# The second layer's gathered tiles, 6 and 7 in turn, in loops over eight pairs, with the last sums on three engines

## The chip, the cores and the metric

One Trainium2 chip; the kernel runs on 1 of its cores. The metric is the time of one launch in device microseconds, as the median of several runs. PE is the engine that multiplies matrices (PEld its loading of weights), DVE, ACT and POOL are the vector, scalar and GpSimd engines, and SP's queue issues most DMAs.

## The reference

A graph network with 12,500 nodes of 32 features and 200,000 edges (`src`, `dst`, sorted by `dst`), in two layers. Each adds to `x` a sum over the edges that end in a node:

```python
h = relu(layernorm(x))
# layer 1: a message per edge from h[src], 4 edge values and an MLP of 32 edge features
x = x + segment_sum(message(h[src], sh, mlp(edge_feat)), dst) + self_interaction(h)
h = relu(layernorm(x))
# layer 2
x = x + (1 + eps) * h + segment_sum(h[src], dst)
```

## The kernel before

Edges are worked in tiles of 128, 8 tiles a group, 2 groups a pair; there are 98 pairs. Nodes lie 98 to a partition (`SLOTS`). Layer 1 takes the first two thirds of the time and isn't touched. In its shadow it also prepares a part of layer 2: for 4 of each pair's tiles (`PRE`) the count matrices described below are made and written to `pre_table` in HBM.

Layer 2 needs, for each edge, the row `h[src]` added to node `dst`. The rows are held as three bf16 parts (`SPLIT` = 96 columns). The 16 tiles of a pair go two ways:

- 6 tiles (`GATHERED`) are gathered: POOL issues one indirect DMA a tile (L558) from `table_2` in HBM into `z_split[u]` (u is the pair's parity), DVE makes one-hot matrices (L1460), and PE multiplies them (`window_sums`, L789) into a window of 128 nodes. DVE adds the window to `acc_sb` (L1492).
- 10 tiles (`CTILES`) are counted. For a counted tile, a matrix says how often the node (partition p, slot s) sends to each of 12 target nodes (`SPAN`): 128 partitions by 98x12 columns. DVE makes two comparisons (`keyed`, L1476 and L1478), PE three matmuls of 396 columns (L973), and ACT copies the counts from PSUM to `counts[u]` (L738). 4 of the 10 are those prepared in layer 1: `pre_in` on SP loads them (1188 KB, L450). The other 6 are made online. Then, during the next pair, `counted_sums` runs 98 matmuls, one a slot: weights `h_split[:, s, :]` (96 columns), moving `counts[:, :, s, :]` (10 x 12 = 120 columns), all accumulated in `last_bank` (L940). ACT copies the sum out (`counted_out`, L720), PE transposes it (`turned`, L952), ACT copies again (L727), PE multiplies it into a window of 128 nodes (`counted_window`, L958), and DVE adds that (L1498).

The order of each engine is written out by hand. A pair is 6 steps k = 0 to 5. In step k PE makes the counts of online tile k, then, from k = 1, a fifth of the 98 sums of the pair before; `turned` stands at the end of step 1, and the gathered products with `counted_window` at the end of step 2 (`WINDOWS_AT`). DVE keys two tiles ahead, makes the one-hots in its steps 0 and 1 and adds in step 4. Pairs 0 and 1 have no prepared tiles, so 10 steps each. Pairs 0 to 3 are written out on PE, ACT and DVE, the other 94 run in loops whose body is 2 pairs, 47 turns of it.

Buffers that tie engines: two PSUM buffers for the counts, each to be copied by ACT before PE's second next tile; `z_split[u]` and `idx[u]`, two each. POOL gathers pair i after the window of pair i-2 (`s_win`) and after its indices have landed. SP's order in the loop is `idx_in` of a later pair, then `pre_in` of this one; `idx_in` waits for the gathers that used its buffer, `pre_in` for PE's end of the pair before.

The end: `acc_sb` is turned to node-major in 7 chunks of up to 15 slots (`parts_to_node_major`, L810), two PSUM buffers; per chunk DVE sums the three parts in three reductions of 5 slots (L1374) and adds them to `x_nm` (L1380), and SP writes it out (L465).

## Time and profile before

| what | us |
|---|---|
| median of 3 runs (lowest, highest) | 3054.37 (3053.5, 3057.95) |
| the profiled execution | 3057.07 |
| its span in the profile | 3055.3 |
| busy in it: PE, DVE, ACT, POOL | 2512.1, 2621.1, 2465.5, 2162.6 |
| layer 2 on PE, from its first matmul to the last output's issue | 2113.75 to 3053.2 |

The profile is one execution. Its views used here are the page (totals and slices), groups of instructions by line, busy time in given stretches, the timeline of one engine, and the DMA queues of a stretch. Times in a timeline count from the span's start; a row of it may merge several instructions in a row. The end of a matmul is modelled and matmuls overlap, so the pace of PE is read from start to start.

### The profile page before, as it was taken

Reading aid. Unit: us, or ns where it says so; the run is one execution under the profiler, and the core shown is the slowest. Engines: PE = TensorE matmul, PEld = TensorE weight load, DVE = VectorE, ACT = ScalarE, POOL = GpSimd, SP = SyncE. Lnnn points to the kernel's source line nnn. Section 1 sums busy time; section 2 is a strip of 40 time slices with the busy share of each in tenths; the row PEclk is TensorE's granted clock in tenths of the full one; section 3 lists DMA queues with packets and bytes.
Section 4 is the critical chain, followed back from the end, with each engine's and each line's share of the span. In section 5 each row is a group of like instructions: output and inputs, shape, how many; then the busy total and the mean of one; then the engine's idle time right before and its main releaser. Section 6 shows DMA issues by size and latency. Waiting matters only on the chain.

```text
span 3055.3 us, 82088 instructions
## 1 busy us (share of the span) xinstructions
PE 2512.1 (82%) x21529; PEld 1907.1 (62%) x21530; DVE 2621.1 (86%) x5050; ACT 2465.5 (81%) x5717; POOL 2162.6 (71%) x2188
## 2 busy tenths in 40 slices
PE   5777777777777777877777777775999999999999
PEld 3555555555555555555555555553888888888887
DVE  7999999999999999999999999997666666666665
ACT  4688888888888888888888888884877777777774
POOL 7677777777777777777777777774666666666663
PEclk8899999999999999999999999996999999999998
DMA  3223222322332333233233323222444444444443
GB/s 105 57 75 92 90 83 84 91 89 78 92 91 78 89 91 91 76 91 92 74 93 90 88 78 91 81 86 75 145 144 146 158 144 146 158 144 148 156 144 109
DMA packets 199337, 315.47 MB, mean 103 GB/s; under 512 B 112351, under 2 KB 172960, under 8 KB 174368
## 3 DMA queue, kind: packets, MB, share of 16 engines
q1 hardware_dynamic: 130434, 274.78, 25.7%
q0 software_dynamic: 68864, 40.21, 8.1%
q8 instruction: 19, 0.31, 0.0%
q14 instruction: 20, 0.16, 0.0%
HBM read 192.39 MB, written 122.41 MB: 103 GB/s over the span
## 4 chain that ended last, share of the span: by engine, by line
PE 39%; POOL 21%; issue 17%; DVE 9%; ACT 6%; DMA 6%; DVEq 1%; SPq 0%; ACTq 0%; POOLq 0%
POOL z_split L508 21%; PE last_bank L940 15%; PE banks L973 10%; PE banks L880 8%; DMA z_split<-table,idx 4%; ACT space_keys L628 3%; DVE space_edges L1246 3%; ACT space_nodes L738 2%; PE banks L852 2%; DVE space_edges L1239 2%; DMA idx<-in_src 1%; PE win_bank L789 1%; PE banks L864 1%; PE win_bank L958 1%; DVE h_split L1343 1%
## 5 line engine op out<-in xcount | busy, mean ns | idle before, releaser
L508 POOL DMA_INDIRECT z_split<-table,idx x1564 | 1518.1, 971 | 515.1 <-issue 477.0
L880 PE MATMUL banks<-w_sb,space_edges 128*128 128x256 f32 x3136 | 788.0, 396 | 303.7 <-DVE space_edges L1246 299.1
L880 PEld LDWEIGHTS banks<-w_sb,space_edges 128*128 128x128 f32 x3136 | 597.0, 197 | 461.8 <-ACT space_edges L604 185.6
L558 POOL DMA_INDIRECT z_split<-table,idx x588 | 601.1, 1022 | 298.2 <-DMA idx<-in_src_gathered 143.5
L789 PE MATMUL win_bank<-onehot,space_keys 128*32 128x128 f32 x3128 | 378.7, 274 | 153.2 <-DVE space_keys L1278 153.0
L613 ACT ACTIVATE space_edges<-neg_iota,neg_loc 128x128 f32<-128x128 f32 x1564 | 476.5, 394 | 0.7 <-DVE fallback_rows L1137 0.7
L789 PEld LDWEIGHTS win_bank<-onehot,space_keys 128*32 128x32 f32 x3128 | 326.2, 110 | 230.4 <-DVE acc_sb L1196 223.7
L1257 DVE TENSOR_REDUCE space_keys<-space_edges 128x256 f32<-128x2048 f32 x196 | 444.7, 2269 | 0.0
L640 ACT ACTIVATE space_nodes<-banks 128x396 bf16<-128x396 f32 x576 | 284.7, 494 | 197.7 <-PE banks L864 193.1
L738 ACT ACTIVATE space_edges<-banks 128x1188 bf16<-128x1188 f32 x298 | 341.2, 1163 | 118.5 <-PE banks L973 118.5
L973 PE MATMUL banks<-space_keys,is_part 128*128 128x396 bf16 x1788 | 387.6, 334 | 33.7 <-DVE space_keys L1478 17.9
L738 ACT ACTIVATE space_nodes<-banks 128x1188 bf16<-128x1188 f32 x298 | 340.9, 1163 | 92.2 <-PE banks L973 92.2
L1239 DVE TENSOR_TENSOR space_edges<-banks,space_keys 128x768 f32<-128x768 f32 x391 | 371.2, 949 | 43.0 <-ACT space_keys L628 41.8
L628 ACT ACTIVATE space_keys<-z_split,sh 128x24 f32<-128x24 f32 x1564 | 341.8, 303 | 78.7 <-DMA z_split<-table,idx 77.7
L1476 DVE TENSOR_SCALAR is_part<-iota_part,src_part 128x128 bf16<-128x128 f16 x598 | 171.0, 286 | 225.4 <-PE banks L973 194.7
L1478 DVE TENSOR_SCALAR space_keys<-iota_key,key 128x1188 bf16<-128x1188 f16 x598 | 332.5, 556 | 0.2 <-issue 0.2
L940 PEld LDWEIGHTS last_bank<-space_edges,h_split 128*96 128x96 bf16 x4802 | 288.8, 122 | 29.3
L940 PEld LDWEIGHTS last_bank<-space_nodes,h_split 128*96 128x96 bf16 x4802 | 287.5, 122 | 28.8 <-ACT space_nodes L738 0.6
L940 PE MATMUL last_bank<-space_edges,h_split 128*96 128x120 bf16 x4802 | 294.4, 214 | 0.0
L940 PE MATMUL last_bank<-space_nodes,h_split 128*96 128x120 bf16 x4802 | 293.2, 214 | 0.4 <-ACT counted_t L720 0.4
L640 ACT ACTIVATE space_nodes<-last_bank 128x396 bf16<-128x396 f32 x576 | 284.6, 494 | 0.0
L604 ACT ACTIVATE space_edges<-banks,b_sb 64x512 f32<-64x512 f32 x392 | 265.3, 677 | 13.1 <-PE banks L852 6.6
(140 smaller groups left out, 3185.8 us busy)
## 6 DMA issues: line engine op xcount, KB each, us to landing
pre_table<-space_nodes SPq DMA_DIRECT2D x96, 1188.0 KB
space_edges<-pre_table SPq DMA_DIRECT2D x48, 1188.0 KB
space_nodes<-pre_table SPq DMA_DIRECT2D x48, 1188.0 KB
z_split<-table,idx POOLq DMA_INDIRECT x2152
space_keys<-in_edge_t SPq DMA_DIRECT2D x196, 128.0 KB
idx<-in_src SPq DMA_DIRECT2D x196, 4.0 KB
sh<-in_sh SPq DMA_DIRECT2D x196, 16.0 KB
table<-h_split SPq DMA_DIRECT2D x5, 384.0 KB, 2.3
```

The lines of the kernel that those rows point to most:

```text
L508: pool.indirect_dma_start(out=z[j][:, t, :], out_offset=None, in_=table_dram, in_offset=bass.IndirectOffsetOnAxis(ap=idx[j][:, t:t + 1], a ...
L558: pool.indirect_dma_start(out=z_split[u][:, t, :], out_offset=None, in_=table_2, in_offset=bass.IndirectOffsetOnAxis(ap=idx[u][:, t:t + 1] ...
L613: act.activation(distance[:, t, :], neg_iota[:, :], ACT.Abs, scale=-1.0, bias=neg_loc[:, bass.ds(g * TILES + t, 1)]).then_inc(s_distance, 1)
L628: act.activation(z_v[:, t // 4, :, t % 4, :], z[j][:, t, 0:3 * MUL].rearrange("p (m i) -> p m i", m=3), ACT.Copy, scale=sh_sb[j][:, t, 0:1 ...
L640: act.activation(staged[u][:, t, b * BANK_KEYS:(b + 1) * BANK_KEYS], pre_ps[(ROUNDS * u + r) % 2], ACT.Copy).then_inc(s_pre_staged, 1)
L738: act.activation(counts[u][:, t, :, :].rearrange("p (b s) n -> p b (s n)", b=3), counts_ps[(online_before(i if isinstance(i, int) else FIR ...
L789: mm = pe.matmul(win_ps[rows_of[k], :], rows[:, t, :], onehot[:, t, :], start=(t == 0), stop=(t == tiles - 1))
L880: mm = pe.matmul(w_ps[q][:, t, :], hid[q][:, t * P:(t + 1) * P], w2_sb[:, :], start=True, stop=True)
L940: mm = pe.matmul(counted_ps.rearrange("d (t n) -> d t n", n=SPAN), h_split[:, s, :], counts[1 - u][:, :, s, :], start=(s == 0), stop=(s == ...
L973: mm = pe.matmul(counts_ps[(phase + k) % 2][:, b, 0:BANK_KEYS], is_part[b4][:, :], is_key[b4][:, b * BANK_KEYS:(b + 1) * BANK_KEYS], start ...
L1239: dve.tensor_tensor(prod_bc[q][:, :, 0:3, :, :].rearrange("p t m o i -> p m t (o i)"), w[:, :, 192:256].unsqueeze(1).broadcast_to([P, 3, 4 ...
L1257: dve.tensor_reduce(sm[:, :, :, :].rearrange("p t c o -> p (t c o)"), products_bc[:, 0:1024 * halves].rearrange("p (n i) -> p n i", i=MUL) ...
```

## The change

- Even pairs gather 6 tiles as before (`FEW`), odd pairs 7 (`GATHERS`). An odd pair so has 9 counted tiles: 4 prepared, 5 online (pair 1: 9 online). Its steps are 5, and the sums over its counts, which run during the even pair after it, move 108 columns, not 120. Tile 0 of the odd pairs' counted arrays is skipped (`SKIP`).
- The gathered products stand in the last step but two (`windows_at`): step 3 of 6 in even pairs, step 2 of 5 in odd ones, step 7 of 10 in pair 0 and 6 of 9 in pair 1. `turned`, ACT's copy of it and DVE's additions move with them.
- 10 pairs are written out (`PEELED`), and the loops of PE, ACT and DVE have a body of 8 pairs (`UNROLL`), 11 turns of it. The loops of POOL and SP keep their body of 2 pairs.
- At the end the third reduction of each of the 6 full chunks goes: ACT copies those 5 slots' parts from PSUM to `parts_sb`, and POOL adds the three parts to `x_nm`, one after the other. DVE keeps two reductions and a shorter addition. PE's transposes into a buffer also wait for ACT's copy, the output's DMA for POOL's additions.

```diff
 OUT_CHUNKS = -(-SLOTS // OUT_CHUNK)
+SHARED = SLOTS // OUT_CHUNK
...
-GATHERED = 6
-CTILES = 2 * TILES - GATHERED
+FEW, GATHERED = 6, 7
+CTILES = 2 * TILES - FEW
 SPREAD = CTILES * SPAN
 FAR_COL, ANY_COL, BASE_COL, LO_COL = 2, 6, 7, 8
 ROW = LO_COL + CTILES + CTILES % 2
 
 PRE = 4
 FIRST_PRE = 2
-ONLINE = CTILES - PRE
 SPOTS = (2, 2, 2, 2, 2, 2)
 ROUNDS = 3 * PRE
 KEYED = 4
 AHEAD = 2
-WINDOWS_AT = ONLINE // 2 - 1
-ADD_AT = WINDOWS_AT + 2
-TURN_AT = WINDOWS_AT - 1
-HALVES = [(0, GATHERED // 2), (GATHERED // 2, GATHERED)]
+GATHERS = (FEW, GATHERED)
+SKIP = [n - FEW for n in GATHERS]
+ONLINE = [CTILES - PRE - n for n in SKIP]
+WHOLE = [CTILES - n for n in SKIP]
+PEELED, UNROLL = 10, 8
 
 
 def message_tiles(g):
     return LAST_TILES if isinstance(g, int) and g == LAST else TILES
 
 
-def online_tiles(i):
-    return range(CTILES) if isinstance(i, int) and i < FIRST_PRE else range(PRE, CTILES)
-
-
-def online_before(i):
+def online_tiles(i, u):
+    return range(SKIP[u] if isinstance(i, int) and i < FIRST_PRE else SKIP[u] + PRE, CTILES)
+
+
+def online_before(i, half, u):
     if isinstance(i, int) and i < FIRST_PRE:
-        return CTILES * i
-    return ONLINE * i + FIRST_PRE * PRE
-
-
-def piece(i, k):
-    steps = len(online_tiles(i)) - 1
+        return WHOLE[0] * u
+    return sum(ONLINE) * half + (sum(WHOLE) - sum(ONLINE) + ONLINE[0] * u)
+
+
+def phase_of(i):
+    return online_before(i, i // 2, i % 2)
+
+
+def windows_at(i, u):
+    return len(online_tiles(i, u)) - 3
+
+
+def piece(i, u, k):
+    steps = len(online_tiles(i, u)) - 1
     return range(SLOTS * (k - 1) // steps, SLOTS * k // steps)
...
-        counted_t = sb("counted_t", [SPLIT, SPREAD])
+        counted_t = [sb(f"counted_t{u}", [SPLIT, SPREAD]) for u in range(2)]
...
+        parts_sb = [oh[:, :, :].rearrange("p t n -> p (t n)")[:, 512:512 + BANK_SLOTS * SPLIT]
+                    .rearrange("p (s r d) -> p s r d", r=PARTS, d=D) for oh in onehot]
...
-                sp.wait_ge(s_z[1][u], 16 * GATHERED * gathers)
+                sp.wait_ge(s_z[1][u], 16 * GATHERS[u] * gathers)
...
+                if c < SHARED:
+                    sp.wait_ge(s_parts_add, PARTS * (c + 1))
...
+            pool.memset(counted_t[1][:, 0:SKIP[1] * SPAN], 0.0).then_inc(s_zero, 1)
...
-                for t in range(GATHERED):
+                for t in range(GATHERS[u]):
...
+            for c in range(SHARED):
+                a = c * OUT_CHUNK + 2 * BANK_SLOTS
+                nodes = x_nm[:, a:a + BANK_SLOTS, :]
+                pool.wait_ge(s_parts, c + 1)
+                for n in range(PARTS):
+                    if n:
+                        pool.wait_ge(s_parts_add, PARTS * c + n)
+                    pool.tensor_tensor(nodes, nodes, parts_sb[c % 2][:, :, n, :], ALU.add)\
+                        .then_inc(s_parts_add, 1)
...
-            for i in range(1, 4):
-                counts_out(i, i % 2)
-            with act.Fori(2, PAIRS // 2) as n:
-                for u in range(2):
-                    counts_out(2 * n + u, u)
+            for i in range(1, PEELED):
+                counts_out(i, i // 2, i % 2, phase_of(i))
+            with act.Fori(0, (PAIRS - PEELED) // UNROLL) as n:
+                for m in range(PEELED, PEELED + UNROLL):
+                    counts_out(UNROLL * n + m, UNROLL // 2 * n + m // 2, m % 2, phase_of(m))
             for u in range(2):
-                counted_out(PAIRS + u)
+                counted_out(PAIRS + u, u)
                 turned_out(PAIRS + u, u)
+            for c in range(SHARED):
+                act.wait_ge(s_nm[1], c + 1)
+                if c >= 2:
+                    act.wait_ge(s_parts_add, PARTS * (c - 1))
+                act.activation(parts_sb[c % 2].rearrange("p s r d -> p (s r d)"),
+                               counts_ps[c % 2][:, 2, 0:BANK_SLOTS * SPLIT], ACT.Copy).then_inc(s_parts, 1)
...
+                        pe.wait_ge(s_parts, c - 1)
...
+                skip = SKIP[1 - u]
+                for s in piece(i, u, k):
+                    mm = pe.matmul(counted_ps[:, skip * SPAN:].rearrange("d (t n) -> d t n", n=SPAN),
+                                   h_split[:, s, :], counts[1 - u][:, skip:, s, :],
                                    start=(s == 0), stop=(s == SLOTS - 1))
...
-                    if k == TURN_AT and (not isinstance(i, int) or i >= 2):
-                        turned(i)
-                    if k == WINDOWS_AT:
-                        pe.wait_ge(s_z[1][u], 16 * GATHERED * (n + 1))
-                        pe.wait_ge(s_onehot[1], len(HALVES) * (i + 1))
+                        counted_sums(i, half, u, k)
+                    if k == windows - 1 and (not isinstance(i, int) or i >= 2):
+                        turned(i, u)
+                    if k == windows:
+                        pe.wait_ge(s_z[1][u], 16 * GATHERS[u] * (half + 1))
...
-            for i in range(4):
-                second_layer(i, i // 2, i % 2)
-            with pe.Fori(2, PAIRS // 2) as n:
-                for u in range(2):
-                    second_layer(2 * n + u, n, u)
-            for k in range(1, ONLINE):
-                counted_sums(PAIRS, 0, k)
-            turned(PAIRS)
+            for i in range(PEELED):
+                second_layer(i, i // 2, i % 2, phase_of(i))
+            with pe.Fori(0, (PAIRS - PEELED) // UNROLL) as n:
+                for m in range(PEELED, PEELED + UNROLL):
+                    second_layer(UNROLL * n + m, UNROLL // 2 * n + m // 2, m % 2, phase_of(m))
+            for k in range(1, ONLINE[0]):
...
-                    a, b = c * OUT_CHUNK, min((c + 1) * OUT_CHUNK, SLOTS)
+                    a, b = c * OUT_CHUNK, min(c * OUT_CHUNK + 2 * BANK_SLOTS, SLOTS)
...
-                a, b = HALVES[q]
+                a, b = GATHERS[u] * q // 2, GATHERS[u] * (q + 1) // 2
...
-                    if t == ADD_AT:
+                    if t == windows + 2:
...
+            for i in range(PEELED):
+                second_layer(i, i // 2, i % 2, phase_of(i))
+            with dve.Fori(0, (PAIRS - PEELED) // UNROLL) as n:
+                for m in range(PEELED, PEELED + UNROLL):
+                    second_layer(UNROLL * n + m, UNROLL // 2 * n + m // 2, m % 2, phase_of(m))
...
-    def counted(a):
-
-        return a.reshape(PAIRS, 2 * TILES, P)[:, GATHERED:].transpose(2, 0, 1).reshape(P, PAIRS * CTILES)
+    def counted(a, none):
+
+        tiles = a.reshape(PAIRS, 2 * TILES, P)[:, FEW:].copy()
+        if none is not None:
+            tiles[1::2, 0:SKIP[1]] = none
+        return tiles.transpose(2, 0, 1).reshape(P, PAIRS * CTILES)
```

## Rows read from the trace of the kernel before

**Rows 1.** The page: PE's busy tenths in 40 slices, and its granted clock

```profile
PE   5777777777777777877777777775999999999999
...
PEclk8899999999999999999999999996999999999998
```

**Rows 2.** Stretches: length; busy of PE, PEld, DVE, ACT, POOL; PEclk; DMA share; GB/s

```profile
2146.05:3025.25 879.20, 865.54 (x12003) 744.20 (x12001) 578.67 (x1630) 681.31 (x769) 577.57 (x565) 1.00 0.46 149
2164.41:2173.46 9.05, 9.05 (x126) 7.75 (x126) 6.16 (x18) 7.13 (x9) 5.88 (x8) 1.00 0.49 156
2604.28:2613.27 8.99, 8.99 (x126) 7.76 (x126) 5.55 (x17) 6.76 (x8) 6.18 (x8) 1.00 0.47 152
2613.27:2622.64 9.37, 9.06 (x127) 7.75 (x126) 6.63 (x18) 7.43 (x10) 6.08 (x7) 1.00 0.45 146
```

**Rows 3.** Timeline of PE in a pair of the loop: start, us, instructions

```profile
2604.28 1.18 PE L973 MATMUL banks<-space_keys,is_part 128*128 128x396 bf16 x6 [0.30 <-ACT space_nodes L738]
...
2607.96 0.49 PE L789 MATMUL win_bank<-onehot,z_split 128*96 128x128 bf16 x6
...
2611.62 0.66 PE L973 MATMUL banks<-space_keys,is_part 128*128 128x396 bf16 x3
2612.13 1.22 PE L940 MATMUL last_bank<-space_nodes,h_split 128*96 128x120 bf16 x20
```

**Rows 4.** Timeline of PE at the end: the last pair's 98 sums

```profile
3025.85 5.36 PE L940 MATMUL last_bank<-space_nodes,h_split 128*96 128x120 bf16 x98 [0.45 <-ACT counted_t L720]
3031.05 0.25 PE L952 MATMUL win_bank<-identity,counted_t 96*120 96x96 f32 x1
```

**Rows 5.** Timeline of ACT, around the start of the next pair

```profile
2613.98 2.21 ACT L738 ACTIVATE space_nodes<-banks 128x1188 bf16<-128x1188 f32 x2 [0.33 <-PE banks L973]
```

**Rows 6.** Timeline of PE in pair 0

```profile
2125.29 0.88 PE L789 MATMUL win_bank<-onehot,z_split 128*96 128x128 bf16 x6 [7.80 <-DMA z_split<-table,idx]
2125.96 2.19 PE L973 MATMUL banks<-space_keys,is_part 128*128 128x396 bf16 x6
...
2133.48 1.72 PE L973 MATMUL banks<-space_keys,is_part 128*128 128x396 bf16 x6 [0.29 <-ACT space_edges L738]
```

**Rows 7.** DMA queues, 2125 to 2185 us, written-out pairs: packets, MB, share of 16

```profile
q8 instruction: 7, 0.11, 0.8%
```

**Rows 8.** All DMA queues that moved anything, 2185 to 2980 us, in the loop

```profile
q1 hardware_dynamic: 25016, 105.73, 38.0%
q0 software_dynamic: 16704, 12.86, 8.1%
```

**Rows 9.** The gathers' line: POOL's idle time before one, by releaser: us, times

```profile
  DMA idx<-in_src_gathered: 143.5, 91
  issue: 138.4, 451
```

**Rows 10.** Gathers and additions of POOL, by form: busy us, mean ns

```profile
L558 POOL DMA_INDIRECT z_split<-table,idx x588 | 601.1, 1022 | 298.2 <-DMA idx<-in_src_gathered 143.5 <-issue 138.4 <-PE win_bank L789 13.7
...
L527 POOL TENSOR_TENSOR space_nodes<-space_nodes,h_split 128x512 f32<-128x512 f32 x5 | 5.8, 1151 | 25.9 <-ACT h_split L697 25.9
...
L527 POOL TENSOR_TENSOR space_nodes<-space_nodes,h_split 128x192 f32<-128x192 f32 x1 | 0.5, 540 | 0.0
```

**Rows 11.** Timeline of PE and DVE in the last 20 us

```profile
3034.17 4.61 PE L810 MATMUL banks<-identity,acc_sb 96*128 96x96 f32 x30 [0.47 <-DVE acc_sb L1498]
3036.41 1.79 DVE L1374 TENSOR_REDUCE onehot<-banks 128x160 f32<-128x480 f32 x3 [2.30 <-PE banks L810]
...
3049.44 1.55 PE L810 MATMUL banks<-identity,acc_sb 96*128 96x96 f32 x8 [0.17 <-DVE x_nm L1380]
...
3051.70 1.01 DVE L1374 TENSOR_REDUCE onehot<-banks 128x160 f32<-128x480 f32 x2
3052.75 0.42 DVE L1380 TENSOR_TENSOR x_nm<-x_nm,onehot 128x256 f32<-128x256 f32 x1
```

More of the change, by code:

```diff
@@ L719, in counted_out @@
                     act.wait_ge(s_turned, i - 2)
-                act.activation(counted_t[:, :], counted_ps, ACT.Copy).then_inc(s_counted_t, 1)
+                used = slice(SKIP[u] * SPAN, SPREAD)
+                act.activation(counted_t[u][:, used], counted_ps[:, used], ACT.Copy).then_inc(s_counted_t, 1)
             def turned_out(i, u):
@@ L762, in far_flag, with far_sums @@
                                      min_val=0, max_val=1)
-            def far_sums(k, i, j, rows, group, flag):
+            def far_sums(k, i, j, rows, group, flag, gathered_tiles=0):
                 with pe.If(flag):
@@ L933, in counted_sums, with turned @@
                     elif u == 0:
-                        pe.wait_ge(s_pre_in[1], 8 * i - 16)
+                        pe.wait_ge(s_pre_in[1], 16 * half - 16)
                     else:
-                        pe.wait_ge(s_pre_in[0], 8 * i - 8)
+                        pe.wait_ge(s_pre_in[0], 16 * half)
                     if not isinstance(i, int) or i >= 2:
                         pe.wait_ge(s_counted_t, i - 1)
-                for s in piece(i, k):
-                    mm = pe.matmul(counted_ps.rearrange("d (t n) -> d t n", n=SPAN), h_split[:, s, :],
-                                   counts[1 - u][:, :, s, :],
+                skip = SKIP[1 - u]
+                for s in piece(i, u, k):
+                    mm = pe.matmul(counted_ps[:, skip * SPAN:].rearrange("d (t n) -> d t n", n=SPAN),
+                                   h_split[:, s, :], counts[1 - u][:, skip:, s, :],
                                    start=(s == 0), stop=(s == SLOTS - 1))
-                if k == len(online_tiles(i)) - 1:
+                if k == len(online_tiles(i, u)) - 1:
                     mm.then_inc(s_counted, 1)
-            def turned(i):
+            def turned(i, u):
                 pe.wait_ge(s_counted_t, i - 1)
@@ L959, in counted_window, with second_layer @@
                   .then_inc(s_counted_win, 1)
-            def second_layer(i, n, u):
-                phase = online_before(i if isinstance(i, int) else FIRST_PRE + u)
-                for k in range(len(online_tiles(i))):
-                    tile, b4 = online_before(i) + k, (phase + k) % KEYED
+            def second_layer(i, half, u, phase):
+                before, windows = online_before(i, half, u), windows_at(i, u)
+                for k in range(len(online_tiles(i, u))):
+                    tile, b4 = before + k, (phase + k) % KEYED
                     if k == 0:
@@ L1464, in one_hot, with keyed @@
                     ALU.is_equal).then_inc(s_onehot[1], 1)
-            def keyed(i, u, k):
-                tiles = online_tiles(i)
-                if k >= len(tiles):
-                    i, u, k = i + 1, 1 - u, k - len(tiles)
-                phase = online_before(i if isinstance(i, int) else FIRST_PRE + u)
-                tile, b4, column_of = online_before(i) + k, (phase + k) % KEYED, CTILES * i + online_tiles(i)[k]
+            def keyed(i, half, u, phase, k):
+                n = len(online_tiles(i, u))
+                if k >= n:
+                    i, half, u, phase, k = i + 1, half + u, 1 - u, phase + n, k - n
+                tile, b4 = online_before(i, half, u) + k, (phase + k) % KEYED
+                column_of = CTILES * i + online_tiles(i, u)[k]
                 if not (isinstance(i, int) and tile < KEYED):
@@ L1501, in base_of, with second_layer @@
                 return dve.value_load(table[0:1, i, j:j + 1], min_val=0, max_val=NODES - 1)
-            def second_layer(i, u):
-                old = not isinstance(i, int) or i >= 2
-                for t in range(len(online_tiles(i))):
-                    keyed(i, u, t + AHEAD)
+            def second_layer(i, half, u, phase):
+                old, windows = not isinstance(i, int) or i >= 2, windows_at(i, u)
+                for t in range(len(online_tiles(i, u))):
+                    keyed(i, half, u, phase, t + AHEAD)
                     if isinstance(i, int) and i == 0 and t < n_steps:
                         residual(t)
-                    if t < len(HALVES):
+                    if t < 2:
                         one_hot(i, u, t)
@@ L1544, in _ @@
             for t in range(AHEAD):
-                keyed(0, 0, t)
-            second_layer(0, 0)
-            for i in range(1, 4):
-                second_layer(i, i % 2)
-            with dve.Fori(2, PAIRS // 2) as n:
-                for u in range(2):
-                    second_layer(2 * n + u, u)
+                keyed(0, 0, 0, phase_of(0), t)
+            for i in range(PEELED):
[3 more added lines that the diff above has]
+                    second_layer(UNROLL * n + m, UNROLL // 2 * n + m // 2, m % 2, phase_of(m))
             for i in (PAIRS, PAIRS + 1):
@@ L1593, in by_tile @@
         return a[place].reshape((GROUPS, P, TILES) + a.shape[1:])
-    def counted(a):
-        return a.reshape(PAIRS, 2 * TILES, P)[:, GATHERED:].transpose(2, 0, 1).reshape(P, PAIRS * CTILES)
+    def counted(a, none):
[3 more added lines that the diff above has]
+        return tiles.transpose(2, 0, 1).reshape(P, PAIRS * CTILES)
     def gathered(a):
-        return a.reshape(PAIRS, 2 * GROUP)[:, 0:GATHERED * P].reshape(PAIRS, P, GATHERED)
+        out = np.zeros((PAIRS, P, GATHERED), a.dtype)
+        for u, n in enumerate(GATHERS):
+            out[u::2, :, 0:n] = a.reshape(PAIRS, 2 * GROUP)[u::2, 0:n * P].reshape(-1, P, n)
+        return out
     arrays = {
```

64 lines of the change are left out of this document (34 added, 30 removed).

## The prediction

> **What bounds the kernel now.** First the slices: in the last third PE is busy 9 tenths in each slice at a granted clock of 9 tenths or more, and the other engines are not [rows 1]. Then the stretches: 96 pairs take 879.2 us, 9.16 a pair; PE is busy 865.5 of it at clock 1.00 (the 2.4 GHz level), ACT 681, DVE 579, POOL 578. PE's weight loads, 744, lie beside its matmuls [rows 2]. Then the timeline of PE, start to start, which gives the prices. Three matmuls of 396 columns take 0.51 us, 168 ns each. The 98 sums of the last pair run from 3025.85 to 3031.05, 53.1 ns each at 120 columns. The 6 gathered products take 0.34 us, 56.7 ns each at 128 columns [rows 3, 4]. All three are the columns at 2.4 GHz plus 3 ns (165, 50, 53.3). A pair is then 18 x 0.168 + 98 x 0.0531 + 0.34 + some 0.35 for the two small fp32 products, 8.93 of the 8.99 that a pair inside the loop's body takes. The pair at the body's end takes 9.37 [rows 2]: the jump back costs 0.38 us. So layer 2 is PE's own list of work and the change is priced there; what has to be watched is who comes second.
>
> **The change part by part.** The sum is for the profiled execution, 3057.07 us (span 3055.3); the median of the runs shown lies 2.7 lower, at 3054.37.
>
> *One online tile less in each odd pair.* It takes away 0.505 us and adds a gathered product, 0.057: 0.45 a pair. For the 48 odd pairs from pair 3 on, -21.5. Pair 1, which has no prepared tiles, is in the item on pair 0.
>
> *Narrower sums.* In 108 columns instead of 120, each of 98 matmuls loses 12 columns, 5.0 ns at 2.4 GHz by the column law above: 0.49 us a pair, for 48 pairs -23.5, and 0.5 more for the last pair at the end. The trace has no matmul under 120 columns with 96 columns of weights; the bounds are this and nothing (a pace that can't fall under the 53.1 ns seen). I take the full gain, since 120, 128 and 396 columns lie on one line [rows 3, 4].
> The Trainium skill ("TensorE: Matmul & The Clock Gate", LDWEIGHTS) gives a weight load as its columns over 1.2 in ns, 80 ns for 96. By that alone the loads would set the pace and the sum would lose this item. The trace has a load and a matmul every 53.1 ns, so it doesn't agree, but a floor somewhere below 53 stays a rival.
>
> *ACT's copies.* In an even pair PE makes counts 0 and 1 in a row, and count 2 needs the copy of count 0. It began 0.71 us after PE's start (2613.98 against 2613.27, where the row of rows 2 begins), takes half of 2.21, and PE restarts about 0.14 after: 2.0 us. PE now comes back after 1.01 + 19 x 0.048 = 1.93, before the change after 2.1, so the copy is late by some 0.06: 48 times, +2.9 [rows 5]. The bounds are 0 and 0.15. In odd pairs a step has 24.5 sums of 120 columns, so there is room.
>
> *Loop body.* 47 turns become 11: 36 jumps of 0.38 less, -13.7.
> Against it stands code. The DMA queue that carries instructions in packets of 16 KB moved 7 of them in 60 us, while PE ran pairs that are written out and the first turn of its loop, and none in the 795 us after [rows 7, 8]: PE then ran from what it holds, two pairs, some 2.6 packets. Eight pairs are some 10.5 packets. Whether it holds as many no row shows: the bounds are no further packet, and all of them in every turn. If they come again, then (a) a pair with its code arriving took 9.05 against 8.99 [rows 2], so 0.06 for 92 more pairs, +5.5, and (b) at each of 10 jumps back the target isn't there and PE stands for one packet and its latency. A packet takes 0.8% x 16 x 60 / 7 = 1.1 us [rows 7]; with some latency on top and what is queued on PE off, I take 1.6 a jump, +16 (bounds 0 and 4). I take the case of packets that come again, as four times the code is far from what was seen to be held.
> The Trainium skill ("Runtime: NRT & Kernel Launch", Instruction fetch mechanics) gives PE's store as 128 KiB, refilled in blocks of 16 KiB, and says that a taken branch to a block not in it stalls for a fetch. That is 8 blocks against the estimate of 10.5, so it speaks for (b); the absence of packets over two pairs agrees with more than the two blocks that the same section names.
> DVE's body also grows to eight pairs. DVE keys two tiles ahead, has 34% idle [rows 2] and meets its jump after its additions, some 4 us before PE needs the next tile, so a wait like PE's is hidden there; without that cover it would cost up to 10 x 1.6.
>
> *Pair 0.* PE waited 7.80 us at step 2 for the first gathers, which land at about 2125.2, and then did seven more tiles, bound by ACT's copies at 1.25 each (six from 2125.96 to 2133.48), up to pair 1's first at about 2134.5 [rows 6]. With the products at step 7, five of those are done meanwhile. Two and pair 1's first remain, at about 2128.4: -6.1. Pair 1's ninth tile adds -0.5: together -6.6. What is late next are the gathers of pair 1, issued by 2132 and needed past 2135.
>
> *Gathers.* POOL takes 1.022 us a gather [rows 10] and 0.307 to the next (138.4/451) [rows 9]. In 143.5 us it waited for indices, which come behind a 1188 KB load on the same queue. 13 gathers per two pairs are 17.3 us and perhaps 0.3 for its loop, against PE's 17.1 without fetches and 17.5 with them. So POOL goes from spare to equal. PE's window waits for it only when the whole run of 637 gathers is later than PE: from 2115.5, 847 + 7 us end at 2970, and with 3 us of landing and two steps after it pair 97 ends at about 2976. PE by the items above ends it at 3025.3 - 40.7 = 2984.6. POOL costs nothing then, by 8 us; at 1.36 a gather with 0.3 a turn it would cost 7. The moved products cost PE nothing; the next gather into the same buffer waits for its indices anyway, which land after the window.
>
> *The end.* DVE's 1.79 + 0.66 us a chunk of 15 slots and PE's 2.22 alternate now: 19.0 us from 3034.17 to 3053.17 [rows 11]. After, DVE has two reductions (1.19) and an addition of 320 elements (0.48, between 0.42 for 256 and 0.66 for 480), so PE's transposes run on: 98 x 0.148 = 14.5, and the last chunk's 1.6. -2.9. POOL adds 160 elements three times: 192 elements took 0.54, 512 took 1.15 [rows 10], so 0.48 and a wait each, 1.75 a chunk, inside PE's 2.22. If its price didn't fall with size, 1.15 each, six chunks would end the kernel 6 us later than now; I take the slope.
> The seventh tile's indices, the extra memset and SP's waits I cost at nothing: the indices ride in the same transfer, the memset (96 x 12 values) stands in POOL's work of the first microseconds, and SP waits for what is done by then; at most some 0.3 us.
>
> Sum: -21.5 - 23.5 + 2.9 - 13.7 + 5.5 + 16 - 6.6 - 0.5 - 2.9 = -44.3. From the profiled 3057.07 that is 3012.8, against the median **3010**.
>
> **The rivals.**
> 1. *PE's code stays held* (no (a), no (b)). PE would gain 65 us, but then POOL's run ends last: pair 97 at 2976 instead of 3025.3, 49 us, and 3.4 at the end: 3002; with POOL quicker than I think down to 2989. For it: no packet in 795 us; against: only 2.6 packets were held then.
> 2. *The sums don't get quicker* (a floor at 53 ns). Without 24 and without ACT's 2.9: 21 less, 3031. For it: no row below 120 columns; against: the line through three widths.
> 3. *Dearer jumps*: 4 us each instead of 1.6, with DVE's own fetch behind it: 3034.
> 4. *Slower*: at each jump back PE goes on only after its store is refilled, 10.5 packets of 1.1 us, 11.6 us in place of 1.6: 10 x 10 = 100 more, 3110. It turns the sign from 6.0 us a jump on. Against it: the written-out pairs ran on while packets came, at 9.05 us.
> 5. *The change doesn't relieve PE*: POOL, slowed by DVE on their way to the same memory, at 1.42 a gather instead of 1.33 needs 57 us more: pair 97 ends at 3033, 8 us later than now, and with the 3.4 of the end the time is 3058. Against it: 1.022 is the mean under DVE's present load.
>
> **How the numbers follow.** My forecast 0.45 (its own range 3002 to 3021, from jumps of 0.8 to 2.5 us and ACT's bounds), rival 1 0.23, rival 2 0.10, rival 3 0.12, rival 4 0.06, rival 5 0.04. Time 3010. For 8 in 10: down to 2994 within rival 1, up to 3038, past rivals 2 and 3, which leaves out rivals 4, 5 and the low end of rival 1. Faster by over 0.2% (6 us, about what a measurement of this kernel tells from no change): 0.89. Within: 0.04. Slower: 0.07.
>
> **What would show it.** In the profile after: single pairs of 8.5 us on PE inside the loop, sums of 48 ns; packets of 16 KB throughout layer 2, and every eighth pair a gap of some 2 us on PE; if there is neither, rival 1, with PE waiting for `z_split` in the last pairs. POOL with little or no wait for indices. Pair 0 without a wait of PE near 8 us. At the end PE's transposes without gaps and POOL's additions near 0.5 us. A time over 3048 means rival 4 or 5, and the forecast's ground is wrong.

## The result: slower, and the profile after

The changed kernel takes 3074.98 us (median of four runs, 3069.65 to 3076.23) against 3053.93 of before beside it: ratio 1.0065, 95% interval 1.0051 to 1.0078. The forecast was 3010, in a range of 2994 to 3038. The profiled execution took 3073.79 us, span 3071.5. All of the loss is in the second layer and behind it. Lines of the page of after that answer to [rows 1, 7], rows of its chain of waits around one jump back (start, us, what held the chain), and the second layer's waits and DMA queues, 2200 to 3000 us:

```profile
span 3071.5 us, 81050 instructions
...
PE   4777777777777777777777777776999999999998
...
PEclk9899999999999999999999999997999999999999
...
q8 instruction: 165, 2.70, 0.4%
q14 instruction: 120, 0.98, 0.1%
```

```profile
2353.00 2.75 issue
2355.75 0.09 DVEq L1582
...
2358.27 1.23 issue
2359.50 1.72 PE banks L1007 x6
```

```profile
PE banks L1007 <- issue: 30.3, 8, 4.1
...
PE banks L1007 <- DVE space_keys L1512: 7.2, 2, 3.7
```

```profile
q8 instruction: 136, 2.23, 1.1%
q14 instruction: 95, 0.78, 0.3%
```

Ten times, some 75.8 us (eight pairs) apart, PE runs nothing for 3.6 to 4.2 us. In the list of waits eight of these stands are "issue", that is, PE waits for no semaphore that the profile shows; the other two are put down to DVE's keys. PE has the keys of a pair's first two tiles from before DVE's jump, since DVE works two tiles ahead, and before_pe8 below has the same stand with DVE's code as it was. The chain alone would mislead: its row of 2.75 us is DVE's stand at DVE's own jump (its neighbour is of DVE's queue), during which PE still works, and only 1.23 us of PE's stand are in it. before_dve8 has such rows in its chain too and loses nothing. Where [rows 8] had no instruction packet in 795 us, 136 of 16 KB come in 800. The page's slices still show PE at 9 tenths; a stand of 4 us in 76 does not show there. PE around one jump back (the 25 sums end the body, the six matmuls begin it), and what DVE does there:

```profile
2354.35 1.49 PE L975 MATMUL last_bank<-space_edges,h_split 128*96 128x120 bf16 x25
...
2356.05 0.25 DVE L1510 TENSOR_SCALAR is_part<-iota_part,src_part 128x128 bf16<-128x128 f16 x1 [2.92 <-issue]
...
2359.50 1.72 PE L1007 MATMUL banks<-space_keys,is_part 128*128 128x396 bf16 x6 [3.67 <-issue]
...
2361.02 1.28 PE L975 MATMUL last_bank<-space_nodes,h_split 128*96 128x108 bf16 x12
...
2363.10 0.79 PE L975 MATMUL last_bank<-space_nodes,h_split 128*96 128x108 bf16 x7 [0.80 <-issue]
...
2364.67 2.00 PE L975 MATMUL last_bank<-space_nodes,h_split 128*96 128x108 bf16 x20
...
2369.23 1.12 PE L975 MATMUL last_bank<-space_nodes,h_split 128*96 128x108 bf16 x20
```

The same in stretches (columns as in [rows 2]):

```profile
2351.80:2355.70 3.90, 3.90 (x61) 3.50 (x58) 0.57 (x2) 2.31 (x2) 2.83 (x3) 1.00 0.26 54
2355.70:2359.50 3.80, 0.14 (x3) 0.00 (x1) 2.68 (x7) 0.27 (x2) 3.16 (x3) 1.00 0.68 221
2359.50:2363.10 3.60, 2.80 (x19) 2.00 (x19) 1.48 (x4) 2.21 (x2) 2.69 (x4) 0.57 0.47 159
2363.10:2366.64 3.54, 3.54 (x31) 3.04 (x31) 0.69 (x2) 1.16 (x1) 0.33 (x1) 0.50 0.07 14
2366.64:2371.85 5.21, 5.17 (x78) 4.45 (x76) 3.32 (x11) 3.53 (x4) 1.94 (x2) 0.98 0.04 8
```

Three costs stand in these rows. PE is idle for 3.67 us at the jump. It is idle again for 0.80 us, 3.6 us later. And between them, once it has been idle, its granted clock is 0.57, then 0.50, the 1.2 GHz level, up to 2366.6: 20 sums of 108 columns take 2.00 us there and 1.12 at 2369.23, where the clock is back. This is one of the longer spells; over the ten jumps the low level lasts some 2 to 8.5 us. From the window products of one pair to those of the next, the ten pairs with a jump in them take 15.89 us (mean) where 9.28 is usual in the body: 6.6 us a jump, 66 in all. The first stand is 3.76 of it in the mean and the second some 0.5 (six of the ten jumps have one of over 0.4); the remaining 2.3 or so are an estimate of what the low clock costs.

What stands against it is there too. Between jumps two pairs take 17.13 us (7.85 and 9.28) instead of 17.93, and the last pair's 98 sums, which were 5.20 from start to start [rows 4], take 4.69:

```profile
3040.25 4.85 PE L975 MATMUL last_bank<-space_nodes,h_split 128*96 128x108 bf16 x98 [0.45 <-ACT counted_t L747]
3044.94 0.26 PE L987 MATMUL win_bank<-identity,counted_t 96*120 96x96 f32 x1
```

Pair 0 with the first two tiles of pair 1 (answers to [rows 6]) and the end (answers to [rows 11]), timeline of after:

```profile
2126.08 0.87 PE L822 MATMUL win_bank<-onehot,z_split 128*96 128x128 bf16 x6 [3.52 <-DMA z_split<-table,idx]
...
2129.29 2.17 PE L1007 MATMUL banks<-space_keys,is_part 128*128 128x396 bf16 x6 [0.35 <-ACT space_edges L765]
```

```profile
3048.06 9.15 PE L844 MATMUL banks<-identity,acc_sb 96*128 96x96 f32 x60 [0.47 <-DVE acc_sb L1532]
...
3050.97 1.85 POOL L598 TENSOR_TENSOR x_nm<-x_nm,onehot 128x160 f32<-128x160 f32 x3 [21.36 <-ACT onehot L787]
3051.57 0.86 DVE L1414 TENSOR_TENSOR x_nm<-x_nm,onehot 128x320 f32<-128x320 f32 x1
...
3062.74 0.49 DVE L1414 TENSOR_TENSOR x_nm<-x_nm,onehot 128x320 f32<-128x320 f32 x1
3063.14 1.01 DVE L1408 TENSOR_REDUCE onehot<-banks 128x160 f32<-128x480 f32 x2
3064.19 0.43 DVE L1414 TENSOR_TENSOR x_nm<-x_nm,onehot 128x256 f32<-128x256 f32 x1
```

From the first transpose to the end of the last addition are 16.56 us instead of 19.0. But the span goes on for 6.9 us behind it, in before for 2.1. SP's waits at the end, first of after, then of before:

```profile
SPq L125 <- PEq L125: 4.6, 1, 4.6
```

```profile
SPq L116 <- PEq L116: 0.2, 1, 0.2
```

The closing barrier waits 4.6 us for PE's sequencer, though PE's last transpose ended at 3062.8.

### The profile page after: what moved, and what is told of

Its sections match the earlier page's. It is cut to its first block, busy times and chain, and to the rows that moved or that the text cites. A ratio compares the mean times of both kernels' runs of the same rounds, so it can differ in the third digit from the quotient of the medians.

```text
span 3071.5 us, 81050 instructions
## 1 busy us (share of the span) xinstructions
PE 2485.4 (81%) x21431; PEld 1883.1 (61%) x21432; DVE 2583.8 (84%) x4946; ACT 2420.1 (79%) x5674; POOL 2213.3 (72%) x2256
## 4 chain that ended last, share of the span: by engine, by line
PE 37%; POOL 20%; issue 18%; DVE 10%; DMA 7%; ACT 4%; DVEq 2%; ACTq 0%; SPq 0%; POOLq 0%
POOL z_split L524 19%; PE last_bank L975 14%; PE banks L1007 9%; PE banks L914 8%; DMA z_split<-table,idx 5%; ACT space_keys L654 4%; DVE space_edges L1280 4%; DVE space_edges L1273 2%; PE banks L886 2%; PE win_bank L822 1%; DMA idx<-in_src 1%; PE banks L898 1%; PE win_bank L993 1%; DVE h_split L1377 1%; DVE space_edges L1265 1%
## 5 line engine op out<-in xcount | busy, mean ns | idle before, releaser
L524 POOL DMA_INDIRECT z_split<-table,idx x1564 | 1519.4, 971 | 514.9 <-issue 475.9
L574 POOL DMA_INDIRECT z_split<-table,idx x637 | 640.5, 1006 | 276.2 <-issue 181.7
L1007 PE MATMUL banks<-space_keys,is_part 128*128 128x396 bf16 x1641 | 364.6, 341 | 58.6 <-issue 30.3
L765 ACT ACTIVATE space_nodes<-banks 128x1188 bf16<-128x1188 f32 x249 | 283.4, 1159 | 111.1 <-PE banks L1007 106.2
L1510 DVE TENSOR_SCALAR is_part<-iota_part,src_part 128x128 bf16<-128x128 f16 x549 | 147.3, 268 | 248.4 <-PE banks L1007 197.7
L1512 DVE TENSOR_SCALAR space_keys<-iota_key,key 128x1188 bf16<-128x1188 f16 x549 | 305.5, 556 | 0.0
L975 PEld LDWEIGHTS last_bank<-space_nodes,h_split 128*96 128x96 bf16 x4802 | 277.4, 125 | 42.5 <-issue 13.5
L975 PEld LDWEIGHTS last_bank<-space_edges,h_split 128*96 128x96 bf16 x4802 | 282.6, 121 | 25.9 <-issue 2.4
L975 PE MATMUL last_bank<-space_nodes,h_split 128*96 128x108 bf16 x4802 | 281.6, 213 | 9.3 <-issue 8.9
L975 PE MATMUL last_bank<-space_edges,h_split 128*96 128x120 bf16 x4802 | 287.9, 214 | 1.4 <-issue 1.2
```

The lines of the kernel that those rows point to most:

```text
L524: pool.indirect_dma_start(out=z[j][:, t, :], out_offset=None, in_=table_dram, in_offset=bass.IndirectOffsetOnAxis(ap=idx[j][:, t:t + 1], a ...
L574: pool.indirect_dma_start(out=z_split[u][:, t, :], out_offset=None, in_=table_2, in_offset=bass.IndirectOffsetOnAxis(ap=idx[u][:, t:t + 1] ...
L765: act.activation(counts[u][:, t, :, :].rearrange("p (b s) n -> p b (s n)", b=3), counts_ps[(phase + k) % 2][:, :, 0:BANK_KEYS], ACT.Copy). ...
L975: mm = pe.matmul(counted_ps[:, skip * SPAN:].rearrange("d (t n) -> d t n", n=SPAN), h_split[:, s, :], counts[1 - u][:, skip:, s, :], start ...
L1007: mm = pe.matmul(counts_ps[(phase + k) % 2][:, b, 0:BANK_KEYS], is_part[b4][:, :], is_key[b4][:, b * BANK_KEYS:(b + 1) * BANK_KEYS], start ...
```

## The experiments

Theory A was that the jump to code that PE no longer holds is the loss. The rival B was that something else of the change is: its other DVE and ACT code, contention, or the mixed pairs. Each ratio is to before in the same group of runs: before_u8, before_pe8, before_u4 and after_u4 (before: 3055.49); before_pe6, before_pe8_late, after_u4_short and after_66_u4 (3053.11); before_dve8 and after_skip (3054.03); the last two (3058.96). Groups ran on different chips, so between groups the ratios are compared. before_u8, before_pe8, before_pe6 and before_pe8_late have two runs each.

**before_u8**: before, with nothing changed but the loops' bodies.

```diff
-            for i in range(4):
-                second_layer(i, i // 2, i % 2)
-            with pe.Fori(2, PAIRS // 2) as n:
-                for u in range(2):
-                    second_layer(2 * n + u, n, u)
+            for i in range(10):
+                second_layer(i, i // 2, i % 2)
+            with pe.Fori(0, (PAIRS - 10) // 8) as n:
+                for m in range(10, 18):
+                    second_layer(8 * n + m, 4 * n + m // 2, m % 2)
# and the same on DVE and ACT
```

> The kernel before, with nothing changed but the written-out pairs (10) and the loop body (8 pairs) on PE, DVE and ACT. Theory A (the loop body of 8 pairs is not held by the engines, and each jump back makes PE stand and then run at half clock): instruction packets of 16 KB all through layer 2, at 10 of the jumps PE stands 3.5 to 4 us and then some us at clock 0.50, about 6.5 us a jump as in the changed kernel, less the 36 jumps of 0.38 saved: 3054 + 65 - 14 + 5 = 3110. Rival B (the long gaps of the changed kernel come from its new order: later windows, the seventh gather, waits for z_split or indices): no such gaps here, 3054 - 14 = 3040.

Measured: 3133.64 us, ratio 1.0261 (1.0231 to 1.0291). The longer body alone costs 78 us, more than the whole change; 3110 was expected. The pairs with a jump in them take 17.11 us from window to window instead of 8.96: 8.1 each, 81 in all, where 6.5 each was expected. Short stands between the jumps add some 17. The stand, the second stand and the low clock are those of after:

```profile
2375.13 1.97 PE L973 MATMUL banks<-space_keys,is_part 128*128 128x396 bf16 x6 [3.80 <-issue]
...
2378.24 1.63 PE L940 MATMUL last_bank<-space_nodes,h_split 128*96 128x120 bf16 x14 [0.65 <-issue]
```

**before_pe8**: the diff above on PE alone; DVE and ACT keep bodies of two pairs.

> The kernel before with the loop body of 8 pairs on PE alone; DVE and ACT keep bodies of 2 pairs. Theory A with PE's own code as the cause: as before_u8 within 10 us, about 3105. If it is DVE's code that comes late (DVE waited 2.9 us at its jump in the changed kernel), PE has no gaps of 3.5 us here: about 3045.

Measured: 3136.46, ratio 1.0271 (1.0232 to 1.0309), some 30 us over what was expected, but as before_u8. A row of its chain, in which PE's own stand now lies, and the only instruction packets from 2300 to 2900 us:

```profile
2370.63 3.87 issue
```

```profile
q8 instruction: 95, 1.56, 1.1%
```

The 16 KB packets of q8 are PE's code, and the loss is PE's alone. 600 us hold 7.4 turns of 81.4 us (PE's stands end at 2292.20 and, nine turns later, at 3024.93), so a turn fetches some 12.9 packets. That is more than the 10.5 that the prediction worked out for the whole body, so next to nothing of the body seems to be kept from turn to turn. Those of q14 (8 KB) are DVE's, as the next run shows.

**before_dve8**: bodies of eight pairs on DVE and ACT, two on PE.

> The kernel before with bodies of 8 pairs (10 written out) on DVE and ACT, PE keeping its 2. Theory A (PE's own jump is the price; DVE's stall lies in its lead): packets of 8 KB through the loop, DVE stands 2 to 4 us at its jumps, PE hardly waits: 3054 to 3060. Against it: if a DVE body of 8 pairs costs what PE's does, 3100 or more.

Measured: 3054.95, ratio 1.0001 (0.9991 to 1.0011), with 121 packets on q14 in the whole execution (20 in before) and none on q8 beyond the 19 of before. DVE's code comes all the time and costs nothing, with four buffers of keys and a lead of two tiles. With before_pe8 this splits the longer bodies cleanly: PE all, DVE and ACT nothing that can be told.

**before_u4** and **before_pe6**: where is the edge? Bodies of four pairs with six written out (all engines); bodies of six pairs with eight written out (PE alone).

```diff
-            for i in range(4):
+            for i in range(6):            # before_pe6: range(8)
...
-            with pe.Fori(2, PAIRS // 2) as n:
-                for u in range(2):
+            with pe.Fori(0, (PAIRS - 6) // 4) as n:        # (PAIRS - 8) // 6
+                for m in range(6, 10):                     # range(8, 14)
```

> The kernel before with 6 pairs written out and bodies of 4 pairs on PE, DVE and ACT. Theory A with the limit between 2 and 8 pairs (4 pairs are some 5.3 packets of 16 KB): no packets of 16 KB in the steady loop, 22 jumps of 0.38 instead of 46: 3054 - 9 = 3045. If 4 pairs are not held either: 22 jumps of 6 us, 3054 + 130 = 3180. Rival B: 3045 too.

> The kernel before with a body of 6 pairs on PE alone (8 written out), to bracket what PE holds: 4 pairs were held, 8 were not. 6 pairs are by the packets of the written-out stretch some 7.8 packets of 16 KB. If held: no packets in the steady loop, 14 jumps of 0.5, 3045. If not: 14 jumps of 8 us, 3045 + 105 = 3150.

Measured: 3047.53, ratio 0.9975 (0.9964 to 0.9986), and 3134.15, ratio 1.0265 (1.024 to 1.0289). Queues of before_u4, then of before_pe6, 2300 to 2900 us, and a jump of before_pe6:

```profile
q14 instruction: 81, 0.66, 0.3%
```

```profile
q8 instruction: 100, 1.64, 1.1%
```

```profile
2317.24 2.16 PE L973 MATMUL banks<-space_keys,is_part 128*128 128x396 bf16 x6 [3.53 <-issue]
```

PE holds four pairs (no q8 packet) and not six, which fetch as many packets in 600 us as eight. Six pairs were expected at 3150, with 8 us a jump; a pair with a jump takes 15.42 here, 6.5 us more than usual. The jump on held code takes 0.5 us; 24 fewer of them give some 9 us by the 0.38 of [rows 2], and 8 were measured. By the packets a turn (12.9 for eight pairs, 10.1 for six) a pair is some 1.4 to 1.6 packets, an estimate, so the edge lies between some 100 KB (four pairs) and 150 KB (six).
The Trainium skill ("Runtime: NRT & Kernel Launch", Instruction fetch mechanics) gives PE's store as 128 KiB. The edge agrees with it, and not with the two blocks that the section also names.

**before_pe8_late**: is the stand so long because the 1188 KB load, which SP issues at the same moment, is in the way of the packets? before_pe8, with that load issued only after the pair's transpose.

```diff
             def pre_in(i, u):
+                sp.wait_ge(s_turned, i - 1)
```

> before_pe8 with the load of the prepared tiles (1188 KB) issued only after the pair's transpose, some 2 us into the pair and so after PE's jump, instead of at the pair's start with the jump. Theory E (the fetch of a 16 KB packet at the jump is slow because it meets this load): PE stands about 2 us instead of 4.0, and the clock falls less: 20 to 60 us less than before_pe8's 3136. Theory F (the stall is the fetch's own latency and several blocks in a row): 4.0 us and 3136 as before. Since the load then lands later, at some 8.5 us of the 9 us pair, PE may wait for it by up to 0.5 us a pair in either case.

Measured: 3102.37, ratio 1.0161 (1.0136 to 1.0185). It lies 49 us over its before where before_pe8 lies 81 over its own: 32 us less.

```profile
2369.34 2.16 PE L974 MATMUL banks<-space_keys,is_part 128*128 128x396 bf16 x6 [3.92 <-issue]
2371.29 2.11 PE L941 MATMUL last_bank<-space_nodes,h_split 128*96 128x120 bf16 x19
```

The outcome is neither theory's as it stands: the time of E with the stand of F. The first stand is as long as before (3.5 to 4.1 us over ten jumps), and the clock still falls to 0.50 after it. The second stand is gone (19 sums run in one piece), and so are those in mid-body: a pair with a jump takes 15.48 instead of 17.10. So the load is no cause of the 3.7 to 4 us, and it has a part in the second stand. That PE's next packets queue behind the load fits, but isn't shown by itself, and the load isn't the whole of it: before_pe6 issues it during PE's stand as well and has no second stand of over 0.4 us behind any of its 14 jumps.

**after_u4**: the cure that follows, the change with bodies of four pairs. A turn then holds 30 tiles, no multiple of four buffers, so the keys got two buffers instead of four.

```diff
-KEYED = 4
+KEYED = 2
-PEELED, UNROLL = 10, 8
+PEELED, UNROLL = 6, 4
# the memory of space_keys stays as large as for four
```

> The changed kernel with bodies of 4 pairs and 6 written out, for which the buffers of DVE's comparisons are 2 instead of 4 (22 online tiles a body). Theory A: no stall at the jumps; the narrower sums, the tile less, pair 0 and the end give what was forecast without refetching, 3057 - 61 - 2.7 = 2993, or up to 3002 if POOL's gathers are the limit. Rival B: the gaps stay, 3070 or more. If two buffers are too few, single pairs are longer than 7.85 and 9.28 us by the same amount each.

Measured: 3050.59, ratio 0.9992 (0.9979 to 1.0005), where 2993 to 3002 was expected. PE's packets are gone, DVE's are not, and the timeline at a jump shows what follows from the missing lead:

```profile
2355.57 1.18 PE L1007 MATMUL banks<-space_keys,is_part 128*128 128x396 bf16 x6 [0.37 <-issue]
...
2358.21 0.25 DVE L1510 TENSOR_SCALAR is_part<-iota_part,src_part 128x128 bf16<-128x128 f16 x1 [2.88 <-issue]
...
2358.96 0.68 PE L1007 MATMUL banks<-space_keys,is_part 128*128 128x396 bf16 x3 [1.30 <-DVE space_keys L1512]
```

PE passes its own jump in 0.37 us and waits 1.30 for a key that DVE, which stands 2.88 us at its jump, makes late. Over the 22 jumps this wait is 1.2 to 2.5 us.

**after_u4_short**: after_u4 with DVE's code shorter: the branch for far windows, which is never taken with this input, is left out of DVE's second layer (a part of the computation is missing there).

```diff
-                    if t == windows + 1:
-                        with dve.If(flag):
-                            far_windows(i, u)
```

> after_u4 with DVE's code in layer 2 made shorter: the branch for edges out of the window, which this data never takes, is left out on DVE alone (PE keeps it). In after_u4 PE stood 1.3 to 2.5 us at each jump for DVE's comparison, while packets of 8 KB came all through the loop. Theory A (a body that its engine does not hold costs a stall at the jump, here DVE's, laid bare by the two buffers): no packets of 8 KB in the loop, no wait of PE for DVE at the jump, four pairs take 34.3 + 0.5 instead of 36.4 us: 3050 - 23 x 1.6 = 3013 or a little less. Rival C (two buffers alone make DVE late at the pair's start, whatever its code): the waits stay, 3050. Rival D (POOL's gathers are the limit once PE is quicker): PE waits for z_split, 3020 to 3035.

Measured: 3009.15, ratio 0.9854 (0.9835 to 0.9873). q8 and q14 move nothing in the loop; waits from 2200 to 3000 us:

```profile
PEld banks L1007 <- ACT space_nodes L765: 11.4, 22, 0.6
...
PE banks L1007 <- issue: 8.4, 22, 0.4
...
DVE is_part L1510 <- issue: 1.1, 7, 0.2
```

41 us for code that never runs but lies between the instructions that do. It settles what held after_u4 at its jumps: DVE's fetch, not the two buffers by themselves, since these are still there. The 16 us between 3009 and the 2993 expected for after_u4 are not explained by it.

**after_66_u4**: are the mixed pairs a burden of their own? The change with 6 gathered tiles in every pair, bodies of four, four buffers.

```diff
-FEW, GATHERED = 6, 7
+FEW, GATHERED = 6, 6
-PEELED, UNROLL = 10, 8
+PEELED, UNROLL = 6, 4
# and the memset of counted_t is given one tile's width
```

> The changed kernel with 6 gathered tiles in every pair and bodies of 4 pairs (6 written out), four buffers for the comparisons: the later windows, pair 0, the shared end and the loops, without the seventh gather and the narrower sums. Theory A: before_u4's 3047.5, less 6 for pair 0's wait, less 2.4 for the end (19.0 us became 16.6 in the changed kernel's trace): 3039. Rival B (the later windows cost PE): 3047 or more, with pairs over 8.96 us.

Measured: 3042.43, ratio 0.9968 (0.9955 to 0.9981), with pairs of 8.95 and PE not waiting for DVE. To after_u4_short, whose pairs of 7.88 and 9.27 come from the alternation, are 33 us: two pairs take 17.15 instead of 17.9, 36 us for 48, and at the close PE's sequencer is 4.3 us late instead of 1.3. So the alternation gives nearly what was priced (0.88 for two pairs, 42) and is no burden.

**after_skip**: a version that keeps every branch and hides DVE's stand. Bodies of four pairs and four buffers; the buffer number jumps by two at the third pair of a body (30 + 2 is a multiple of four), so only two tiles a turn have the short distance, and they are not those beside DVE's jump.

```diff
-PEELED, UNROLL = 10, 8
+PEELED, UNROLL = 6, 4
+def turns(m):
+    return 2 * max(0, m // 4 - 1)
+def first_of_turn(m):
+    return m >= 8 and m % 4 == 0
...
-                    dve.wait_ge(s_counts_mm, tile - KEYED + 1)
+                    dve.wait_ge(s_counts_mm, tile - (2 if first_of_turn(m) and k < 2 else KEYED) + 1)
...
-                second_layer(i, i // 2, i % 2, phase_of(i))
+                second_layer(i, i // 2, i % 2, phase_of(i) + turns(i))
```

> The changed kernel, all of its branches kept, with bodies of 4 pairs (6 written out) and four buffers for DVE's comparisons. 22 tiles a body do not divide by four, so the buffer's number jumps by two in the middle of the body, at the start of its third pair, where two tiles then wait for the tile two before instead of four; at the loop's jump DVE keeps its full lead. Theory A (PE's stalls in after_u4 came from DVE's own fetch at the jump, which a lead of four buffers hides): packets of 8 KB go on, PE doesn't wait for DVE at the jump, and the time is that of after_u4_short, 3009, within 5 us. Rival C (the lead of four is not enough for DVE's fetch with this order): PE waits at the jumps as in after_u4, 3020 to 3050.

Measured: 3012.10, ratio 0.9861 (0.9845 to 0.9878). It beats both kernels. DVE stands as long as ever, and PE doesn't wait for it:

```profile
2317.36 1.18 PE L1015 MATMUL banks<-space_keys,is_part 128*128 128x396 bf16 x6 [0.37 <-issue]
2317.45 0.25 DVE L1519 TENSOR_SCALAR is_part<-iota_part,src_part 128x128 bf16<-128x128 f16 x1 [3.17 <-issue]
```

**after_skip_oldend** and **after_skip_p10**: does the shared end make PE late at the close, or the place of PE's code? The first takes after_skip with the end of before; the second takes it with ten pairs written out.

```diff
-SHARED = SLOTS // OUT_CHUNK
+SHARED = 0            # oldend; and DVE adds all three blocks of a chunk
...
-PEELED, UNROLL = 6, 4
+PEELED, UNROLL = 10, 4            # p10
```

> The version with the spare buffers, with the end of before put back: DVE alone adds three blocks of five slots a chunk. In the profile after and in the version with the spare buffers, SP's last instruction waits 4.6 and 4.3 us for PE's sequencer (0.2 in before), some 8.3 us after PE's last transpose (about 4 in before). Theory A: the shared end brings this, so it gains 2.4 us up to the last addition and loses 4.1 behind it: with the old end the wait is 0.2, the last addition comes 2.4 us later, and the time is 1.7 us less, 3010.4 where 3012.1 was measured. Theory B: it comes from where PE's code lies in memory, whatever the end does: the wait stays between 1 and 4.5 us and the time is 2.4 us more at most, 3014.5.

> The version with the spare buffers with 10 pairs written out instead of 6, loop bodies of 4 as there: PE's code behind the loop lies four pairs further on, and nothing else at the end changes. Theory A (the shared end itself makes PE late at the close): SP's last wait for PE's sequencer stays at 4.3 us. Theory B (where PE's code lies): it changes by more than 1 us, to anything between 0.2 and 5. One jump of the loop less and four more written-out pairs on all engines: the time otherwise stays within 1 us of 3012.

Measured: 3013.61, ratio 0.9854 (0.9838 to 0.9871), and 3015.01, ratio 0.9868 (0.9851 to 0.9884): by the time no difference that can be told. The rows decide; first oldend, then p10:

```profile
SPq L133 <- PEq L133: 0.2, 1, 0.2
```

```profile
SPq L133 <- PEq L133: 4.3, 1, 4.3
```

Between these runs theory A holds: the wait comes and goes with the shared end. But the shared end alone doesn't set its length: after_66_u4 has that end and waits 1.3 us. The time that theory A gave, 3010.4, was not met. From the first transpose to the span's end the old one takes 21.64 us (2988.16 to 3009.8) and the shared one in after_skip 23.14 (2986.36 to 3009.5): in these two executions the shared end loses 1.5 us.

## Why the prediction was wrong

The step that failed is (b) of "Loop body": "PE stands for one packet and its latency ... I take 1.6 a jump, +16 (bounds 0 and 4)". The mechanism was the right one: packets of 16 KB come again, and PE stands at every jump back. Its size was off. Each jump costs 6.6 us over a pair of the body, 66 for ten, where 1.6 + 0.38 were in the sum (19.8): +46.2. Three things were not in the price:
- The stand is 3.67 us at the jump shown, 3.76 in the mean, 3.5 to 4.3 over the experiments, though the packet takes 1.0 (the last section). Even the upper bound of 4 had only this.
- The second stand, of 0.4 to 1.5 us at six of the ten jumps (up to 2.5 in before_u8). It goes when the large load is issued later (before_pe8_late).
- The 1.2 GHz level after the stand, for some 7 us at the jump shown. The sum held a stall as costing only its own length.

Rival 3 had the stand itself right, 4 us, but not what follows it, and so gave 3034. Rival 4's side came true: the sign turns from 6.0 us a jump on, and 6.6 were measured. That is luck, for its reason was wrong: one packet moves while PE stands, not ten, and its 3110 is far off as well. The bound of 4 us a jump had no row behind it. [rows 7] showed packets only for straight code, which runs on while they come; nothing in it spoke of a jump. The size of the body was low too (10.5 packets, some 12.9 fetched), without effect on the case chosen.

The other terms, from the sum of 3012.8 to the 3073.79 measured (+61.0):
- *Tile less, narrower sums, ACT.* Two pairs should have taken 17.05 (17.93 - 0.45 - 0.49 + 0.06) and take 17.13, +3.8 for 48. A sum of 108 columns takes 47.9 ns (4.69 / 98) where 48.1 was read off the line through three widths: rival 2's floor isn't there.
- *Code arriving, (a).* The loop's 78 pairs without a jump are in all some 8.4 us over their usual 7.85 and 9.27, priced at 5.5: +2.9.
- *Pair 0.* PE waits 3.52 us instead of 7.80, and pair 1's first tile is at 2129.29 instead of some 2134.5: -5.2 where -6.1 was forecast, as the products ran at 2126.08 and not at 2125.3. +0.9.
- *The end.* -2.4 up to the last addition, near the -2.9 forecast, but then the 4.6 us at the barrier: span's end minus first transpose is 23.44 instead of 21.13, +2.3 where -2.9 stood: +5.2. That the kernel's time ends behind SP's last wait and not at the last addition was left out.
- Time outside the span: 2.3 instead of 1.8, +0.5.
Together 46.2 + 3.8 + 2.9 + 0.9 + 5.2 + 0.5 = 59.5 of 61.0.

DVE was right in after (its stand of 2.92 us is hidden by the lead of two tiles; before_dve8 shows it alone) and its condition too, "without that cover": after_u4 took the cover away and lost 41 us. POOL was no bound: a gather took 1.006 us, and PE waited for one only in pair 0 and once more, 5.2 us in all. With PE's body held, after_skip takes 3012.10. That this is near the forecast of 3010 is chance in part: it has 22 jumps of 0.5 us where the sum had 10 of 2, and the end that came out dearer. Still the sum's other parts stand, and the choice of eight pairs is what made the change lose.

What stays open: why the stand at an absent target is 3.5 to 4.3 us when its packet takes 1. That it isn't the 1188 KB load is shown. Why PE's sequencer is late at the close with the shared end is open too: no packet on q8 moves in the last 8 us of after, so nothing shows it to be code. Nor is it known why a second stand follows some jumps and not others.

## What to carry to other kernels

A loop body gets dearer in one step when it outgrows what the engine holds of its code: count the instruction queue's packets in a steady stretch, and grow the body only while there are none. Here the step was 6.5 to 8 us a jump on PE, while a jump saved is 0.4. Don't take the cause from the chain of waits alone: here it passed through the other engine's stand, and only runs that lengthened one engine's body at a time told whose fetch cost. And where an engine's fetch can't be avoided, give its consumer a lead longer than the stand; code that never runs counts in the body's size as well.

## What the runs showed of the hardware

The packet at the jump shown. Queues of after, 2355.7 to 2359.5 us, the time in which PE stands:

```profile
q8 instruction: 1, 0.02, 1.6%
q14 instruction: 1, 0.01, 0.6%
```

One packet of 16 KB, 1.6% x 16 x 3.8 = 1.0 us of queue time, and PE stands for 3.7. While DVE stands, 2353.13 to 2356.05 us, its queue q14 moves one packet of 8 KB too, 0.9% x 16 x 2.92 = 0.4 us; DVE stands for 2.9 to 3.2 us in after and after_skip. Both have some 2.6 us beyond the transfer.

A stand of PE of 3.7 us is followed by a granted clock of 0.50, while in before the 879 us of [rows 2] had 1.00. Over 2200 to 2960 us of after, PE's busy time, clock, DMA share and GB/s are:

```profile
2200.00:2960.00 760.00, 717.86 (x10044) 0.97 0.48 151
```

At the end, DVE's addition of 320 elements and one of POOL's of 160 start within 0.01 us of each other in each of the six full chunks. In five of them DVE's takes 0.86 us (3051.57) and POOL's 0.52; in the sixth DVE's takes 0.49 (3062.74) and POOL's, which starts at 3062.73, 0.87. So one of the two is some 0.35 us longer each time, mostly DVE's.
